# Criss-cross attention: the column softmax starts with two chunks of one step, then even pairs

**Trace summary.** How to read it: one execution, slowest core, us unless ns; L and a number is a source line. 1 busy time by engine, 2 the same in 40 slices (tenths; PEclk the granted TensorE clock), 3 DMA queues, 4 the chain that set the end, 5 groups by cost and what they waited for, 6 DMA issues and landing times.

```text
span 493.1 us, 14477 instructions; the slowest of 8 cores (491.2 to 493.1 us)
## 1 busy us (share of the span) xinstructions
PE 481.3 (98%) x5140; PEld 451.9 (92%) x5140; DVE 321.7 (65%) x529; ACT 197.9 (40%) x605; POOL 119.2 (24%) x133
## 2 busy tenths in 40 slices
PE   8999998899999999999999999999999999999997
PEld 4688997679999999999999999999999999999997
DVE  3799997677666765476665565556666665566662
ACT  4489997567777778431111111111111112111110
POOL 5477773763444300110000000000010001000000
PEclk9999999999999999999999999999999999999999
DMA  7989995547777778987888887888788887888543
GB/s 212 325 310 324 256 281 175 128 140 166 180 181 175 183 172 208 230 221 195 213 215 225 225 215 206 221 227 221 213 214 213 216 210 203 226 226 216 168 149 129
DMA packets 39765, 103.71 MB, mean 210 GB/s; under 512 B 5648, under 2 KB 11792, under 8 KB 39696
## 3 DMA queue, kind: packets, MB, share of 16 engines
q1 hardware_dynamic: 39696, 102.78, 77.4%
HBM read 80.35 MB, written 22.41 MB: 208 GB/s over the span
## 4 chain that ended last, share of the span: by engine, by line
PE 78%; DVE 7%; issue 6%; DMA 4%; POOL 1%; SPq 1%; ACT 1%; DVEq 1%; ACTq 0%; POOLq 0%
PE bank L574 16%; PE bank L586 14%; PE bank L665 14%; PE bank L666 14%; PE bank L670 14%; PE bank L467 4%; DMA xa<-xt 3%; DVE q_rows L820 2%; PE bank L520 2%; DVE nmax_row L805 2%; DVE xa_hi L786 2%; DMA xc<-x 2%; POOL k_cols L447 1%; POOL q_cols L446 1%; ACT xa_hi L691 0%
## 5 line engine op out<-in xcount | busy, mean ns | idle before, releaser
L665 PE MATMUL bank<-mix_hi,w_v_hi 128*128 128x384 f32 x384 | 131.4, 342 | 0.0
L666 PE MATMUL bank<-mix_hi,w_v_lo 128*128 128x384 f32 x384 | 129.1, 336 | 0.0
L940 DVE TENSOR_TENSOR mix_sum<-bank,mixed 128x384 f32<-128x384 f32 (+2 forms) x100 | 76.0, 822 | 50.5 <-PE bank L586 50.2
L574 PE MATMUL bank<-pt_cols,xc 128*128 128x96 f32 x768 | 91.9, 276 | 1.7 <-DMA xc<-x 0.6
L574 PEld LDWEIGHTS bank<-pt_cols,xc 128*128 128x128 f32 x768 | 88.5, 192 | 2.9 <-issue 2.7
L457 POOL TENSOR_TENSOR e_in<-e_in,factor_t 96x384 f32<-96x384 f32 x24 | 21.6, 900 | 258.9 <-DMA e_in<-row_exps 232.9
L670 PE MATMUL bank<-mix_lo,w_v_hi 128*128 128x384 f32 x384 | 82.3, 335 | 0.0
L983 DVE SCALAR_TENSOR_TENSOR xo<-bank,bias_out,xo 128x384 f32<-128x384 f32 x96 | 56.8, 612 | 31.2 <-PE bank L670 31.2
L759 ACT COPY pt_rows<-bank 128x288 f32<-128x288 f32 x24 | 9.6, 400 | 157.1 <-PE bank L467 157.1
L665 PEld LDWEIGHTS bank<-mix_hi,w_v_hi 128*128 128x128 f32 x384 | 72.1, 188 | 0.1
L666 PEld LDWEIGHTS bank<-mix_hi,w_v_lo 128*128 128x128 f32 x384 | 72.2, 188 | 0.0
(11 more groups left out here) (67 smaller groups left out, 525.6 us busy)
## 6 DMA issues: line engine op xcount, KB each, us to landing
xc<-x SPq DMA_DIRECT2D x96, 192.0 KB, 3.7
xr<-x SPq DMA_DIRECT2D x96, 192.0 KB, 5.2
xo<-xt SPq DMA_DIRECT2D x24, 768.0 KB, 7.5
out<-xo SPq DMA_DIRECT2D x23, 768.0 KB, 4.9
xa<-xt SPq DMA_DIRECT2D x22, 768.0 KB, 8.6
row_exps<-e_rows SPq DMA_DIRECT2D x24, 144.0 KB, 4.3
e_in<-row_exps SPq DMA_DIRECT2D x24, 144.0 KB, 5.0
xa<-xt SPq DMA_DIRECT2D x8, 192.0 KB, 5.5
```

What stands on the lines that cost most here:

```text
L574: last = nc.tensor.matmul(bank[B_Z[s]][:, k * H:(k + 1) * H], xc[n % XC][:, k * P:(k + 1) * P], pt_cols[i % 2][:, s * H:(s + 1) * H], star ...
L665: nc.tensor.matmul(y, w_v[0][:, k, cols], mix_hi[g % 2][:, k, :], start=k == 0, stop=False)
L666: nc.tensor.matmul(y, w_v[1][:, k, cols], mix_hi[g % 2][:, k, :], start=False, stop=False)
L940: return nc.vector.tensor_tensor(mix_sum[g % 2][:, :, cols], bank[C_Z[r]][:, 0:KC * W].rearrange("c (k w) -> c k w", k=KC)[:, :, at], mixe ...
```

**Starting point.**

| what | value |
|---|---|
| time, median of 3 (lowest to highest) | 494.26 us (494.14 to 494.45) |
| the profiled execution: its own time | 494.71 us |
| its span, slowest core | 493.1 us (cores 491.2 to 493.1) |
| TensorE products busy | 481.3 us, 98% |
| VectorE busy | 321.7 us, 65% |
| ScalarE busy | 197.9 us, 40% |
| GpSimd busy | 119.2 us, 24% |
| granted TensorE clock, mean per core | 0.997 to 1.0 |

**Computes.**

```python
q = einsum('bhwc,cd->bhwd', x, Wq) + bq
k = einsum('bhwc,cd->bhwd', x, Wk) + bk
v = einsum('bhwc,cd->bhwd', x, Wv) + bv
sv = einsum('bhwc,bgwc->bhwg', q, k)          # scores along the column, its diagonal masked
sv = where(eye, -1e30, sv)
sh = einsum('bhwc,bhuc->bhwu', q, k)          # scores along the row
a = softmax(concatenate([sv, sh], -1), -1)    # one softmax over both
av, ah = a[..., :H], a[..., H:]
y = einsum('bhwg,bgwc->bhwc', av, v) + einsum('bhwu,bhuc->bhwc', ah, v)
out = y * gamma + x
```

**Patch.** The chunks become step 0, step 1, then (2, 3), (4, 5) and so on to (30, 31). VectorE gathers the keys of steps 0 and 1, behind its last copy of row queries, and GpSimd gathers everything else. TensorE turns the row sums behind the scores of step 1 instead of behind those of steps 2 and 3, and runs fewer products without use. ScalarE keeps the turned step 1 ahead of the exponentials of step 3, and the first two columns of the first product ahead of those of step 4. VectorE's list is put in a new order for the first chunks.

```diff
@@
     assert H == W and 2 * D == P and C == KC * P and TOK == R * W and GR * R == H
     L = W
     GC = W // S
-    chunks = [range(1)] + [range(i, min(i + CHUNK, GC)) for i in range(1, GC, CHUNK)]
+    chunks = [range(i, i + 1) for i in range(CHUNK)] + [range(i, i + CHUNK) for i in range(CHUNK, GC, CHUNK)]
     CH = len(chunks)
     chunk_of = {i: j for j, steps in enumerate(chunks) for i in steps}
     SC = S * CHUNK
@@
     sum_t_made = sem("sum_t_made")
     xc_loaded = sems("xc_loaded", XC)
     q_cols_made = sem("q_cols_made")
+    k_first_made = sem("k_first_made")
     k_cols_made = sem("k_cols_made")
     col_scores_made = sem("col_scores_made")
     col_scores_masked = sem("col_scores_masked")
@@
         if g >= FIRST and (k + 1) * TOK > LO_CUT:
             eng.wait_ge(lo_pool_made, split_count(g, k, False))
 
+    kq_by_col = kq[:, :].rearrange("d (h w) -> d w h", w=W)
+
+    def col_part(i):
+
+        return slice((i % 2) * D, (i % 2 + 1) * D), slice(i * S, (i + 1) * S)
+
     def chunk_cols(j):
 
         return slice(chunks[j].start * S, chunks[j].stop * S)
@@
 
 
         pool.wait_ge(kq_kept, GR)
-        kq_by_col = kq[:, :].rearrange("d (h w) -> d w h", w=W)
 
         def gather_cols(u):
 
             if u >= 2:
                 pool.wait_ge(col_scores_made, 2 * (u - 1))
-            for part in range(2):
-                cols = slice((2 * u + part) * S, (2 * u + part + 1) * S)
-                half = slice(part * D, (part + 1) * D)
+            for i in (2 * u, 2 * u + 1):
+                half, cols = col_part(i)
                 nc.gpsimd.tensor_copy(q_cols[u % 2][half, :, :], kq_by_col[D:P, cols, :]).then_inc(q_cols_made, 1)
-                nc.gpsimd.tensor_copy(k_cols[u % 2][half, :, :], kq_by_col[0:D, cols, :]).then_inc(k_cols_made, 1)
+                if u > 0:
+                    nc.gpsimd.tensor_copy(k_cols[u % 2][half, :, :], kq_by_col[0:D, cols, :]).then_inc(k_cols_made, 1)
 
         for u in range(GC // 2):
             gather_cols(u)
@@
         def score_first_cols(i):
 
             pe.wait_ge(q_cols_made, i + 1)
-            pe.wait_ge(k_cols_made, i + 1)
+            pe.wait_ge(k_first_made, i + 1)
             for s in range(S):
                 score_col(i, s)
 
@@
             if i % 2:
                 return
             pe.wait_ge(q_cols_made, i + 2)
-            pe.wait_ge(k_cols_made, i + 2)
+            pe.wait_ge(k_cols_made, i)
             if i == 2:
                 pe.wait_ge(row_exps_made, GR - 1)
             if i >= 4:
@@
                 pe.wait_ge(consts_made, 1)
                 pe.wait_ge(row_max_made, GR)
                 turn(bank[B_NMAX][0:H, 0:W], nmax_row[:, :], W).then_inc(nmax_turned, 1)
-            if i == 2:
+            if i == 1:
                 pe.wait_ge(row_exps_made, GR)
                 turn(bank[B_SUM][0:H, 0:W], sum_row[:, :], W).then_inc(sum_turned, 1)
 
@@
                 turn_p_rows(0)
 
 
-        BRIDGE_SCORES, BRIDGE_TURN, BRIDGE_MIX = (0, 2, 3, 1, 5, 1), 3, 6
+        BRIDGE_SCORES, BRIDGE_TURN, BRIDGE_MIX = (0, 2, 3, 1), 3, 2
 
         def bridge_scores(i):
             if i < len(BRIDGE_SCORES):
@@
             if i == GC - 2:
                 keep_pt_rows(0)
 
-        pipeline(GC, [(1, within(keep_pt_cols, 1, GC)), (4, lambda i: exp_col(i, 0)),
-                      (0, lambda i: keep_col(i, 0)), (0, keep_first_pt_rows), (4, lambda i: exp_col(i, 1)), (0, lambda i: keep_col(i, 1)),
+        pipeline(GC, [(1, within(keep_pt_cols, 2, GC)), (0, within(lambda i: keep_col(i, 0), 0, 1)), (0, within(lambda i: keep_col(i, 1), 0, 1)), (4, lambda i: exp_col(i, 0)),
+                      (0, within(lambda i: keep_col(i, 0), 1, GC)), (0, keep_first_pt_rows), (4, lambda i: exp_col(i, 1)),
+                      (0, within(lambda i: keep_col(i, 1), 1, GC)),
                       (4, lambda i: exp_col(i, 2)), (4, shrink_rows),
-                      (3, within(keep_pt_cols, 0, 1)), (0, make_w_v_high)])
+                      (3, within(keep_pt_cols, 0, 2)), (0, make_w_v_high)])
 
 
         def split_mix_high(g):
@@
                 dve.wait_ge(bias_out_loaded, 16)
                 nc.vector.tensor_scalar(bias_out[:, :], bias_out[:, :], gam[:, :], None, ALU.mult).then_inc(bias_out_made, 1)
 
+        def first_keys(g):
+
+            if g == GR - 1:
+                for i in range(2):
+                    half, cols = col_part(i)
+                    nc.vector.tensor_copy(k_cols[0][half, :, :], kq_by_col[0:D, cols, :]).then_inc(k_first_made, 1)
+
         def max_rows(g):
             dve.wait_ge(row_scores_made, g + 1)
             nc.vector.tensor_reduce(nmax_row[:, g * R:(g + 1) * R],
@@
             nc.vector.tensor_scalar(q_rows[g % QR][0:D, :], bank[A_KQ[g % len(A_KQ)]][D:P, 0:TOK], bias_kq[D:P, :], None,
                                     ALU.add).then_inc(q_rows_made, 1)
 
-        pipeline(GR, [(2, within(split_high, FIRST, GR)), (2, split_low), (-3, within(max_rows, 0, LATE)), (-1, move_q_rows),
+        pipeline(GR, [(2, within(split_high, FIRST, GR)), (2, split_low), (-3, within(max_rows, 0, LATE)), (-1, move_q_rows), (-1, first_keys),
                       (-2, within(max_rows, LATE, GR)), (0, scale_bias)])
 
 
@@
                 for step in (max_cols, join_max, make_gap):
                     step(chunk_of[i])
 
-        def first_chunks(i):
-
-            turn_sums_back()
-            for step, j in ((scale_row_sums, 0), (max_cols, 1), (add_sums, 0), (join_max, 1), (invert_sums, 0),
-                            (make_gap, 1), (normalise_cols, 0), (make_factor, 0)):
-                step(j)
+        def first_sums(i):
+
+            if i == 0:
+                turn_sums_back()
+            sum_chunk(i)
 
         def turn_factor_back(i):
 
@@
                     dve.wait_ge(row_mixed[r], 1)
                     add_part(0, r, slice(0, W - S))
 
-        pipeline(GC, [(-1, add_first_rows), (-1, keep_last_col), (0, turn_factor_back), (3, within(sum_chunk, GC - 1, GC)),
-                      (2, within(sum_chunk, 1, GC - 1)), (6, mask_cols),
-                      (6, within(max_chunk, 0, 1)), (4, within(first_chunks, 0, 1)),
-                      (6, within(max_chunk, chunks[2].start, GC)), (-1, make_w_v_low)])
+        pipeline(GC, [(-1, add_first_rows), (-1, keep_last_col), (0, turn_factor_back), (2, within(sum_chunk, 4, GC)),
+                      (3, within(sum_chunk, 2, 3)), (6, mask_cols), (6, max_chunk), (5, within(first_sums, 0, 2)),
+                      (-1, make_w_v_low)])
 
 
         def add_rows(g):
```

**Forecast.** The column stage's start, chained through VectorE, was taken to pass any delay to the end, TensorE being gapless from about 110 us. The second product's third column moves from 108.41 to about 110.1, 1.7 us later: 496.0 us, range 494.8 to 497.4.

**Outcome.** Change in run time: +1.8%.

The changed kernel takes 503.41 us (503.17 to 503.78), the kernel before 494.2 us in the same session: the ratio is 1.0185, 95% interval 1.0171 to 1.0199, so it is 9.1 us slower (8.5 to 9.8 us). I forecast 496.0 us. In what follows a ratio is of the undisturbed runs alone, a median is of all runs, so the two need not agree to the last tenth; a time "by its ratio" is the ratio times 494.26 us.

What follows compares the result with a forecast made beforehand.

Steps and rivals of the forecast that it cites:

- small risk: Start of the column stage: fewer filler products leave some 3 us of TensorE idle; the clock risk got no time.
- The chain through VectorE: Start of column stage: step 1's operations delay normalised steps 2 and 3 to near 107 us, the mark by 1.7 us.
- The gain for the first product: First column product: keys off GpSimd, row sums turned earlier, step 0 normalised without a six-column maximum; 0.4 to 0.7 us.
- The rival: Column-stage start: short joins and gaps, early step 1 absorbs the wait, copy near 107.7, time 494.2 us; within 0.2%: 0.20.

**Why the prediction was wrong.**

The forecast was 496.0 us, 1.7 us slower; measured were 503.4 us, 9.1 us slower (8.5 to 9.8). The direction was right, the size was not. The part that was forecast gives 2.2 us of the loss; the rest is a drop of the clock, which the forecast had as a small risk.

**The main cause.** TensorE's clock fell to half. In the changed kernel TensorE waits 3.1 us (3.9 and 4.4 us on two cores) for the normalised columns of steps 2 and 3, with nothing to run, and on every core the granted clock then stood at 0.50 for 7 to 17 us, from between 105 and 110 us on, while TensorE was busy for 92 to 100% of the time. With twelve products without use put into this wait, and no other edit, the late drop was gone from all eight cores and the loss was 4.0 us (2.3 to 5.6) instead of 9.1. By these times about 5 us of the 9 are the late drop. By the distances it is more on the slowest core: from the last row scores to the product of step 10 that core took 55.8 us, 9.5 us more than before; with every wait filled this is 48.9 to 49.0 us on all cores, so 2.6 us are the new order and 6.9 us the clock.

**The step that failed.** "Fewer filler products leave some 3 us of TensorE idle, with a small risk to the clock." The risk was not small, it came true on every core, and at 5 to 7 us it should have been the largest term of a sum that gave it nothing. The cause of the idle time was wrong too. In the 19.5 us behind the last row scores TensorE stood idle 5.5 us (2.7 before), some 3 us more as forecast, but with the numbers of filler products of before put back it was still 5.35 us, and the long wait was as long: it comes from the new order, not from the fillers taken out. That the clock can fall was there to read in the kernel before: TensorE was busy for 2.1 of the 4 us from 80 to 84 us, and six of the eight cores fell to half clock near 84 us. The size was not, as each of those drops was over in about 4 us and the new one held for 7 to 17 us.

The Trainium skill's page "TensorE: Matmul & The Clock Gate" names in its Part 1 two states of this clock, 1.2 and 2.4 GHz; by that rule, every window inside the drop shows 0.50, and the traces agree. In its section "HAM oscillation — how this bites in real kernels" it prices a drop at half of its duration. Here that is too much, by 1.6 to 1.9 us on six cores: on the slowest core half of the late drop's 17.1 us is 8.5 us, and the product of step 10 came 6.9 us later than with every wait filled; on the two cores that had the late drop alone (13.7 and 10.2 us) it came 5.3 and 3.2 us later.

**A second drop, not forecast at all.** Near 92 to 100 us, six of the eight cores of the changed kernel fell to half clock, four for 3.4 us and two for 6.8 us, where TensorE waits for the row maxima (0.75 us) and the row sums (0.92 us) with little else to do. On the slowest core it lasted 3.4 us and cost nothing that the marks show: its second product began 17.3 us behind the last row scores, with every wait filled 17.4 us. With the late wait filled seven of the eight cores had it, five for 6.8 us, and there the third column of the second product came 21.4 to 21.6 us behind the last row scores, against 19.7 us on the core that kept its clock. With fillers in these waits as well, no core fell, and the loss was 2.2 us (1.4 to 3.0). The 1.8 us of the longer early drop rest on those distances; the two times have overlapping intervals.

**What was right.** The chain through VectorE. I had step 1's own sums and normalising ahead of the maximum of steps 2 and 3, the normalised pair near 107 us, 16.0 us behind the last row scores of the profiled core of before (measured 16.7), the second product behind it, and its third column moved by 1.7 us. With the clock kept at 1.00 that column moved by 2.3 us, from 17.4 to 19.7 us behind the last row scores, and the time by 2.2 us: without the clock's drops the time is within the range that I gave, 494.8 to 497.4. That the 2.2 us are the order of the chunks is read from the traces; no run undid the order alone. One link held for another reason than the one I gave: the second product, that of step 1, does not need the normalised pair. It stands behind the turn of step 2 in TensorE's list, and all that its first two columns wait for was there 1.8 us earlier (105.67 against 107.46 us). And the 99.94 us that I compared with is the maximum of steps 3 and 4 in the kernel before, not that of the same pair.

**What was too high.** The gain for the first product, 0.4 to 0.7 us. Where the clock stayed up it was 0.2 us (8.9 against 9.1 us behind the last row scores). The gather of the first keys on VectorE does help: with it undone and all waits filled, the kernel took 3.9 us over before instead of 2.2, of which the distances explain 0.6 us.

**The rival.** I had the copy of the first product's last column come at 107.7 us as before, and 494.2 us. It came at 109.56 us, on a core that was 0.9 us ahead of the profiled one of before, so 2.7 us later.

**How much the fillers matter by themselves.** The kernel before, with its order untouched and only its fillers cut to the new numbers, lost 2.9 us (2.0 to 3.8); its clock fell on all eight cores, on four of them from 96 to about 107 us. The changed kernel with the old numbers in the old places still lost 6.8 us (5.7 to 7.9): none of them stands in the new wait, and its clock fell on all eight cores.

**What to carry to other kernels.**

When a change leaves TensorE without work for a few microseconds ahead of a stage that it bounds, price the drop of the clock first: here the new order cost 2.2 us by its length, and 5 to 7 us more by what the clock did behind its wait of 3.1 us. Fillers belong to waits, not to steps: when an order is changed, read from the new timeline where TensorE stands idle and put them there. Look first whether real work stands behind the wait in the engine's list; here it was two columns of a product. Look at the clock of every core ahead of any chain of waits.

**What the runs showed of the hardware.**

The clock stayed at half far longer than the idle time that preceded it, although TensorE was then busy for 92 to 100% of the time: 7 to 17 us behind a wait of 3.1 to 4.4 us, in products of 96 columns with a new weight load for each. In the kernel before, the drop near 84 us, in the stage with products of 384 columns, was over in about 4 us. No run was made to tell what ends a drop.

Small operations of VectorE on SBUF took either 0.16 us or up to 0.63 us, and the long ones end with GpSimd's copy. The changed kernel, core 1, VectorE and then GpSimd:

```profile
92.70 0.16 DVE L871 TENSOR_TENSOR per_query<-per_query,nmax_row_t 96x3 f32<-96x3 f32 x1 [0.17 <-DVE nmax_row_t L868]
...
94.60 0.62 DVE L877 TENSOR_TENSOR per_query<-per_query,nmax_row_t 96x3 f32<-96x3 f32 x1
```
```profile
93.09 0.66 POOL L451 COPY q_cols<-kq 64x288 f32<-64x288 f32 x1 [1.00 <-PE bank L526]
...
94.53 0.67 POOL L451 COPY q_cols<-kq 64x288 f32<-64x288 f32 x1
```

At 92.70 us GpSimd is idle and the operation takes 0.16 us; the one of 94.60 us ends at 95.22, with GpSimd's copy (95.20). The Trainium skill's page "SBUF — State Buffer", in its section "SBUF: two separate sides", says that an operation of VectorE with two inputs in SBUF and one of GpSimd that reads SBUF exclude each other for the whole instruction; by that rule the later one ends behind the earlier, as these rows show. With the first keys back on GpSimd, whose copies then run without a pause, the first such operation took 0.56 us instead of 0.16, which fits the 0.6 us by which the product is later there; no run had this wait alone. It also bears on what the chunks of one step cost: each brings five or six of these small operations on VectorE.
